# Attention: mask and maxima of the second query tile in one VectorE operation per head

**Trace summary.** One profiled execution on the slowest core, in us unless ns is written; L12 is line 12 of the kernel. 1 busy time (PEld: TensorE's weight loads), 2 busy tenths in 40 slices (PEclk: granted clock), 3 DMA queues, 4 the chain that ended last, 5 costly groups with the idle time before them and its releaser, 6 DMA issues.

```text
span 323.6 us, 6326 instructions
## 1 busy us (share of the span) xinstructions
PE 299.5 (93%) x2224; PEld 237.9 (74%) x2240; DVE 230.0 (71%) x534; ACT 146.9 (45%) x297; POOL 168.2 (52%) x251
## 2 busy tenths in 40 slices
PE   7999899999989999999989999999999999999860
PEld 3867557576667666677788888888888888888650
DVE  4567766878787877859676496684966759677775
ACT  3633364544646555568433433635335352254200
POOL 4950165854536445474362574716546274583754
PEclk9999999999999999999999999999999999999995
DMA  6767594041323110000514050240603205042111
GB/s 187 232 204 235 172 354 141 3 131 32 105 28 93 55 48 7 2 5 5 194 47 151 2 192 4 59 140 4 195 2 110 87 4 195 2 148 81 34 32 32
DMA packets 27540, 30.38 MB, mean 94 GB/s; under 512 B 3026, under 2 KB 18998, under 8 KB 27510
## 3 DMA queue, kind: packets, MB, share of 16 engines
q1 hardware_dynamic: 27012, 29.75, 29.1%
q10 hardware_dynamic: 498, 0.23, 0.3%
HBM read 22.27 MB, written 7.50 MB: 92 GB/s over the span
## 4 chain that ended last, share of the span: by engine, by line
PE 67%; DVE 11%; issue 9%; POOL 8%; ACT 2%; DMA 1%; POOLq 0%; ACTq 0%; DVEq 0%
PE banks L1316 19%; PE banks L1363 11%; PE banks L1246 7%; POOL silu_w L610 5%; PE banks L1273 4%; PE banks L1244 4%; PE banks L1255 4%; DVE m_neg L854 3%; PE banks L1259 2%; PE banks L1299 2%; PE banks L1217 2%; PE banks L1277 2%; PE banks L1203 1%; DMA w_in<-in_L_attn_Wq_dram 1%; PE banks L1186 1%
## 5 line engine op out<-in xcount | busy, mean ns | idle before, releaser
L1316 PE MATMUL banks<-f_hi,up_gate 128*128 128x512 f32 x256 | 97.1, 417 | 2.5 <-DVE hid_w L1043 2.0
L854 DVE TENSOR_REDUCE m_neg<-banks 128x2 f32<-128x512 f32 (+1 forms) x96 | 64.5, 687 | 25.6 <-PE banks L1246 24.5
L610 POOL TENSOR_TENSOR silu_w<-silu,wb_sb 128x512 f32<-128x512 f32 x48 | 62.3, 1311 | 20.7 <-ACT silu L763 15.7
L763 ACT ACTIVATE silu<-banks,gate_b 128x512 f32<-128x512 f32 x64 | 43.6, 684 | 46.3 <-PE banks L1316 29.7
L669 ACT ACTIVATE probs<-banks 128x1024 f32<-128x1024 f32 x64 | 48.4, 808 | 34.2 <-PE banks L1255 34.2
L1043 DVE SCALAR_TENSOR_TENSOR hid_w<-banks,b_cols,silu_w 128x512 f32<-128x512 f32 x48 | 35.8, 746 | 36.2 <-POOL silu_w L610 34.0
L1316 PEld LDWEIGHTS banks<-f_hi,up_gate 128*128 128x128 f32 x256 | 48.2, 188 | 13.0 <-DVE hid_w L1043 4.2
L1363 PEld LDWEIGHTS banks<-down_w,hid_w 128*128 128x128 f32 x384 | 50.1, 191 | 5.7 <-DVE hid_w L1043 1.7
L1363 PE MATMUL banks<-down_w,hid_w 128*128 128x128 f32 x384 | 50.8, 275 | 1.3 <-DVE hid_w L1043 1.3
L1316 PE MATMUL banks<-f_lo,up_gate 128*128 128x512 f32 x128 | 50.0, 391 | 0.0
L540 POOL TENSOR_TENSOR step<-step 1x1 f32<-1x1 f32 x64 | 11.7, 183 | 67.6 <-ACT probs L669 67.6
(11 more groups left out here) (175 smaller groups left out, 477.4 us busy)
## 6 DMA issues: line engine op xcount, KB each, us to landing
wb_sb<-w_rows SPq DMA_DIRECT2D x48, 256.0 KB, 4.5
q_st<-qk_rows SPq DMA_DIRECT2D x8, 384.0 KB
k_st<-qk_rows SPq DMA_DIRECT2D x32, 96.0 KB
x_sb<-in_L_attn_x_dram SPq DMA_DIRECT2D x4, 256.0 KB, 4.2
qk_rows<-qk_parts SPq DMA_DIRECT2D x2, 512.0 KB, 3.2
qk_rows<-qk_parts SPq DMA_DIRECT2D x1, 1024.0 KB, 4.6
qk_rows<-xb_sb SPq DMA_DIRECT2D x1, 1024.0 KB, 4.8
qk_rows<-x SPq DMA_DIRECT2D x1, 1024.0 KB, 5.2
```

The costliest lines, as they stand in the source:

```text
L610: pool.tensor_tensor(silu_w[e % 2][:], silu[e % 2][:], wb_sb[s % 2][:, e, :], ALU.mult).then_inc(silu_w_done, 1)
L763: act.activation(silu[u % 2][:], gate_bank[u % 2], ACT.Silu, bias=gate_b[:, weights_of(u):weights_of(u) + 1]).then_inc(silu_done, 1)
L854: dve.tensor_reduce(dst, max_bank[k % 2].rearrange("p (h k) -> p h k", h=heads), AX.X, ALU.max, negate=True).then_inc(max_done, 1)
L1316: last = pe.matmul(bank, w, f[s % NF][:], start=(k == 0), stop=(k == 2))
```

**Timings so far.**

- time, median of 3 runs (lowest to highest): 326.18 us (326.11 to 328.38)
- profiled execution: time, span of the core: 325.63 us, 323.6 us
- mean granted TensorE clock: 0.99 of full speed
- TensorE busy (matmuls): 299.5 us, 93%
- VectorE busy: 230.0 us, 71%
- ScalarE busy: 146.9 us, 45%
- GpSimd busy: 168.2 us, 52%
- share of the chain that ended last: TensorE, VectorE, issue, GpSimd: 67%, 11%, 9%, 8%

**Computes.**

```python
scores = jnp.einsum('bhqd,bhkd->bhqk', q, k) / jnp.sqrt(jnp.float32(HD))
scores = scores - slopes[None, :, None, None] * positions[None, None, None, :]
causal = jnp.tril(jnp.ones((s, s), dtype=bool))
scores = jnp.where(causal[None, None, :, :], scores, FORESIGHT)
attn = jax.nn.softmax(scores, axis=-1)
out = jnp.einsum('bhqk,bhkd->bhqd', attn, v)
```

**Change tried.** For parts 1 and 2 the mask matmul goes, and the score matmul opens the bank. VectorE takes one tensor_tensor_reduce per head on 256 columns in place of one tensor_reduce per bank: it adds a tile causal_keys (zeros for the first 128 keys, the mask for the other 128) to the scores, scales by -1, writes the result over the scores in the bank, and accumulates the minimum, which is the negated maximum. Part 0 keeps its mask matmul and tensor_reduce. Two VectorE operations build causal_keys once.

```diff
--- before.py
+++ after.py
@@ -78,6 +78,7 @@
         ident_bf = sb("ident_bf", [P, P], BF16)
         causal = sb("causal", [P, P])
         step = sb("step", [1, 2])
+        causal_keys = sb("causal_keys", [P, S])
         causal_bf = sb("causal_bf", [P, 4, P], BF16)
         w_in = sb("w_in", [P, 3, P])
         wqs = sb("wqs", [P, P])
@@ -840,6 +841,8 @@
             dve.tensor_copy(ident_bf[:], ident[:]).then_inc(cast_done, 1)
             dve.wait_ge(causal_loaded, 16)
             dve.tensor_copy(causal_bf[:], causal[:].rearrange("p (o d) -> p o d", o=1).broadcast_to((P, 4, P))).then_inc(cast_done, 1)
+            dve.tensor_scalar(causal_keys[:, 0:P], causal[:], 0.0, None, ALU.mult).then_inc(cast_done, 1)
+            dve.tensor_copy(causal_keys[:, P:S], causal[:]).then_inc(cast_done, 1)
 
             def maxima(b, k):
                 u, part = divmod(k, 3)
@@ -851,7 +854,16 @@
                 else:
                     h0 = HU * u + 2 * (part - 1)
                     dst, heads = m_neg[:, 1, h0:h0 + 2], 2
-                dve.tensor_reduce(dst, max_bank[k % 2].rearrange("p (h k) -> p h k", h=heads), AX.X, ALU.max, negate=True).then_inc(max_done, 1)
+                if part == 0:
+                    dve.tensor_reduce(dst, max_bank[k % 2].rearrange("p (h k) -> p h k", h=heads), AX.X, ALU.max, negate=True).then_inc(max_done, 1)
+                else:
+
+                    dve.wait_ge(cast_done, 4)
+                    for i in range(heads):
+                        scores = max_bank[k % 2][:, S * i:S * i + S]
+                        last = dve.tensor_tensor_reduce(out=scores, in0=scores, in1=causal_keys[:], scale=-1.0, scalar=3e38, op0=ALU.add, op1=ALU.min,
+                                                        accum_out=dst[:, i:i + 1])
+                    last.then_inc(max_done, 1)
 
             def split_m(b):
                 dve.wait_ge(max_done, NBANK * (b + 1))
@@ -1241,10 +1253,11 @@
                     first, heads, width, q0 = HU * u, HU, P, 0
                 else:
                     first, heads, width, q0 = HU * u + 2 * (part - 1), 2, S, P
-                pe.matmul(bank.rearrange("p (h k) -> p h k", h=heads)[:, :, width - P:width], ident_bf[:], causal_bf[:, 0:heads, :],
-                          start=True, stop=False, skip_group_check=True)
+                if part == 0:
+                    pe.matmul(bank.rearrange("p (h k) -> p h k", h=heads), ident_bf[:], causal_bf[:, 0:heads, :],
+                              start=True, stop=False, skip_group_check=True)
                 pe.matmul(bank.rearrange("p (h k) -> p h k", h=heads), q_st[p][0:ROWS_MAX, u, q0:q0 + P], k_st[p][0:ROWS_MAX, first:first + heads, 0:width],
-                          start=False, stop=True, skip_group_check=True).then_inc(s_done, 1)
+                          start=part > 0, stop=True, skip_group_check=True).then_inc(s_done, 1)
 
             def scores_for_exp(b, u):
                 n = 4 * b + u
```

**Predicted.** TensorE was taken to set the pace in the attention batches, with VectorE's added work not fitting its slack. 4 us over seven batches plus 2 us before the first gave 326 + 6 = 332 us, range 321 to 341 us.

**After the run.** The edit cost 0.54% of the run time.

The changed kernel takes 328.46 us (median of 9 runs, 328.10 to 330.48), the kernel before 326.44 us (9 runs): the ratio is 1.0054, with a 95% interval of 1.0031 to 1.0077. It is slower by about half a per cent: 1.8 us by the ratio, 2.0 us between the two medians. 332 us had been forecast.

The account below looks back on a forecast made before the run.

Parts of the forecast that it names:

- the 0.6 us: Attention batches: net loss taken per batch after TensorE's saving and VectorE's slack, 4 us over seven batches.
- TensorE sets the pace in the batches, and VectorE's slack will not hold the new work: Attention batches of 14.5 us, nearly all matmuls: VectorE's 2.1 us wait per batch, less TensorE's 0.9 us, cannot hold 2.5 us.
- The masks give back 8 x 0.11 = 0.9 us per batch: TensorE in each batch: removing 8 mask matmuls of 0.11 us saves 0.9 us, some 7 us over all eight sets.
- VectorE pays 0.3 us more per bank, 2.5 us per batch: VectorE's maxima: two operations per bank take about 1.0 us instead of 0.69 us, adding 8 x 0.3 = 2.5 us per batch.
- a bound of 0.165 us: VectorE's new operations: bound for each one's writing out of its minimum, taken from the smallest VectorE operation.
- the 0.85 to 1.18 us given: VectorE per bank: range forecast for the two operations in place of one 0.69 us reduction, estimated at about 1.0 us.
- The start costs 2 us: The twelve banks before the first batch, which run with little else: 2 us more.
- The prediction's way to a faster kernel, 321 us: VectorE in batches: write-out overlaps, pair costs about 0.8 us, slack holds it, kernel 321 us; faster by over 1%: chance 0.2.

**Why the direction was right and the size wrong.**

The change made the kernel slower by half a per cent (326.44 to 328.46 us). The main cause is the length of VectorE's work per bank of scores. Two operations with their accumulator reads hold a bank for 0.87 us, where one reduction held it for 0.69 us, and with only two banks TensorE and the split (VectorE's two operations behind the last maxima of a batch) wait for that. With the operations on half the columns, which leaves the other 128 keys and the mask out, and nothing else changed, the kernel took 323.62 us, 0.9% less than the kernel before; on all columns it took 0.5% more. Leaving the mask matmuls out alone, with the reduction kept, took 0.7% off.

Late batches put the two halves of the change side by side (us from split to split):

| | mask matmuls kept | mask matmuls gone |
|---|---|---|
| one reduction per bank | 14.49 (before) | 14.16 |
| two operations per bank | 14.82 | 14.67 (the change) |

Down the right column VectorE's part costs 0.51 us, along the top row TensorE's part gives 0.33 us, and 0.18 us per late batch are left. Over all seven batches it is 1.17 us, of which 0.57 us fall into the second one alone: there the second operation of the split took 0.75 us in place of 0.19 us, beside two GpSimd operations that it did not meet in the kernel before.

The prediction said slower, 332 us, by 0.6 us per batch and 2 us at the start; measured are 0.18 us per late batch and 0.7 us at the start. The step that failed is the 0.6 us. It was taken and not worked out, and with the 0.9 us expected back from the masks it means a loss of 1.5 us on VectorE's side: measured are 0.51 us of loss and 0.33 us of gain. Both sides were priced about three times too high, so the direction came out right and the size did not. Its four steps:

- **TensorE sets the pace in the batches, and VectorE's slack will not hold the new work: right.** TensorE was busy for 14.09 of 14.49 us, and doubling the mask matmuls added 0.65 us per batch. VectorE's added work turned into TensorE's standstill, which went from 0.40 to 1.04 us per batch.
- **The masks give back 8 x 0.11 = 0.9 us per batch: mis-sized.** The prediction read the 0.11 us in the chain and took a mask's weight load and its wait on the bank to be shared with the score matmul that stays. Left out alone, the masks gave 0.33 us, and TensorE's work fell by 0.45 us. Bank by bank, the last of the batch gave back 0.10 us, five others 0.02 to 0.07 us each, and two nothing: in one the score matmul waits for VectorE to hand the bank back, with the mask or without it; behind the other the time won went into a wait of 0.16 us for VectorE's normalised output. The 0.11 us in the chain is a mask matmul's passage; it does not tell what comes in its place. The rows show what that may be where a bank gave back little: the weight load of the score matmul (0.19 to 0.20 us) ran beside the mask matmul, and now has nothing behind which to run. The last two banks of a batch, before and after (start, duration; PEld is a weight load):

```profile
118.65 0.28 PE L1244 MATMUL banks<-causal_bf,ident_bf 128*128 128x256 bf16 x1
118.69 0.48 PE L1246 MATMUL banks<-k_st,q_st 104*128 104x512 f32 x1
119.02 0.61 PE L1311 MATMUL banks<-wo,o_norm_t 128*128 128x128 f32 x4
119.46 0.27 PE L1244 MATMUL banks<-causal_bf,ident_bf 128*128 128x256 bf16 x1
...
119.80 0.64 PE L1255 MATMUL banks<-q_st,k_st 112*128 112x256 f32 x4
...
119.46 0.19 PEld L1246 LDWEIGHTS banks<-k_st,q_st 104*128 104x128 f32 x1
```

```profile
120.36 0.50 PE L1259 MATMUL banks<-k_st,q_st 104*128 104x512 f32 x1
120.70 0.61 PE L1324 MATMUL banks<-wo,o_norm_t 128*128 128x128 f32 x4
121.06 0.48 PE L1259 MATMUL banks<-k_st,q_st 104*128 104x512 f32 x1
121.38 0.65 PE L1268 MATMUL banks<-q_st,k_st 112*128 112x256 f32 x4
...
121.03 0.19 PEld L1259 LDWEIGHTS banks<-k_st,q_st 104*128 104x128 f32 x1
```

  From the first bank's first matmul to the next work it is 0.37 us with the mask (118.65 to 119.02), 0.34 us without it. In the second bank the load began with the mask matmul (119.46 us), and now stands just ahead of the score matmul (121.03, 121.06 us); still, from the work ahead of it to the work behind it 0.10 us came back there (0.78 to 0.68 us). Doubling the mask matmuls instead cost 0.65 us per late batch, 0.08 us for each one added against 0.04 us for each one left out; that fits the weight load and the two lost banks alike. No run varied the weight load by itself, so it is a likely part of the reason and not a shown one. The Trainium skill, "TensorE: Matmul & The Clock Gate", section "Back-to-back issue gap", has the spacing of matmuls set by the load and the matmul together; the rows of the first bank agree, with 0.34 us against 0.37 us where one load and one matmul are gone.
- **VectorE pays 0.3 us more per bank, 2.5 us per batch: mis-sized, by about two.** The operation itself was priced well (0.42 us from an addition of that shape, 0.45 us measured), and so was the accumulator read (a bound of 0.165 us, 0.142 us measured). Adding up their durations was the mistake: each following operation starts with the read of the one before, so a bank takes 0.87 us, the low end of the 0.85 to 1.18 us given, and not the 1.0 us taken. A pair adds 0.18 us of holding a bank, 1.4 us over eight banks, and 0.9 us of busy time per batch (11.43 to 12.34 us). The prediction's way to a faster kernel, 321 us, asked for a pair of about 0.8 us. Pairs that follow at once did come every 0.73 to 0.76 us, and the kernel was slower all the same: the reductions had followed each other every 0.60 us (two in 1.29 us), and the masks gave back a third of what that way counted on.
- **The start costs 2 us: mis-sized.** From the last split of x to the first split of maxima the change added 0.7 us. 0.41 us of that went when the two copies that build the mask tile were moved behind GpSimd's memset, beside which they had taken 3.67 and 3.60 us in place of 0.22 us; the stall had not been foreseen, and most of it fell into slack.

Part of what a batch loses is paid at its end, where two banks of the new form stand in a row before the split and the transpose of the maxima. With the old form in those two banks alone, the transpose's wait fell from 0.6 to 0.36 us, a late batch from 14.67 to 14.54 us, and the kernel took 1.0001 times the kernel before (0.9979 to 1.0023); the seven batches came down by 0.95 us together, 0.50 us of it in the second, whose split no longer fell beside GpSimd's work.

**What to carry to other kernels.**

A short matmul's share of the chain need not be its price: look at what loads or waits beside it and will stand alone when it is gone. When work moves to an engine that hands back one of two buffers, price the time from the start to the hand-back, take operations that overlap by their starts and not by their durations, and look first at the end of the stage, where several stand in a row. Look through all the batches and not only the even late ones: half of this change's loss in the batches came with one operation that now stood beside another engine's work. Doing each half of such a change alone shows in two runs that a small net is a gain and a loss.

**What was not expected of the hardware.**

VectorE's copies and scalar operations from SBUF to SBUF stood still beside a GpSimd memset: 128 x 128 values took 3.67 us when started 0.15 us behind a memset of 3.74 us, and ended with it; behind it they took 0.22 us. The casts of the identity and the mask, which the kernel before has too, met the same memset when the mask matmuls alone were left out: in that execution they began 0.26 and 0.39 us behind it and took 3.32 and 3.46 us, against 0.55 and 0.69 us in the kernel before. The Trainium skill, "SBUF — State Buffer", section "Who interferes with whom", says that copies and scalar operations in a two-port mode and GpSimd share a pair of ports, and that whoever issues second is blocked until the first has finished; the trace agrees, 3.67 against 0.22 us.

The subtraction that ends the split of the maxima took 0.19 us in 62 of the 64 splits that the eight traces hold. It took 0.75 us in the second batch of the changed kernel and 0.73 us in that of the kernel with the mask tile built later; both times it began 0.06 to 0.08 us behind a GpSimd operation of 0.18 us and ended some 0.05 us behind the next one of 0.62 to 0.63 us. That the neighbour held it up is read from this and was not varied.

TensorE's clock fell once behind a longer wait. In the profiled execution with the mask tile built later, TensorE stood still for 1.62 us before the transpose of the second set of maxima, and then had half the clock, the 1.2 GHz level, for some 3.5 us; the batch took 16.65 us, against 15.16 us in the changed kernel, whose clock stayed full there (the stretch, its length, busy us of PE, PEld, DVE, ACT and POOL, then the granted clock, 0.51):

```profile
48.50:52.00 3.50, 3.50 (x32) 1.41 (x34) 0.69 (x1) 0.73 (x2) 0.43 (x1) 0.51 0.37 129
```

A standstill of 1.61 us at the same place left the changed kernel's clock full, so the wait alone does not decide it; what does was not tried. Without a trace, the mean clocks hint at how often it happens: 0.986 to 0.988, as in this execution, in 8 of its 12 executions and in 4 of 9 of the changed kernel (329.65 to 330.48 us, the other five 328.10 to 328.46 us), against one of 40 of the kernel before.
